# One block for convolution and scan, a rewritten drain, a shorter warm-up, and filler products on TensorE

## The chip, the cores and the metric

The kernel runs on one core of a Trainium2 chip. The metric is the device time of one execution in microseconds (us). Three runs of the kernel before took 1766.72 to 1769.69 us, median 1768.06 us. The engines are named as in the profile: PE is TensorE (PEld its weight loads), DVE is VectorE, ACT is ScalarE, POOL is GpSimd, SP is SyncE, which here issues every DMA.

## The reference, cut to what matters

The input is 16 images of 128 channels and 64 x 64 pixels. The computation has two parts that follow each other.

```
x = x + conv(ln_over_channels(x))       # 3x3, three bit planes, 8-bit input, rounded and clipped output
t = tokens(x)                           # 4096 tokens of 128 channels in each image
wx = ln(t) @ W.T
wx = (wx - mean) / sqrt(var + eps) * gamma + beta     # mean, var over all tokens of all images
for each token: y = sigmoid(wx + y @ V.T)             # y of the token before, zero at the start
out = t + y
```

The normalisation of wx needs the mean and variance over everything, so the recurrence can't start before the last wx is there.

## The kernel before, in words

**Part one (function phase1).** Work goes in 32 units of two slabs of 1024 pixels; four slabs are an image. For a unit, DVE, ACT and POOL normalise x (stats_x, normalise, dac), PE transposes it (transpose_q), and the three engines make six transformed planes (a fast 3x3 scheme with six components m0 to m5), each split in a high and a low f16 part (high on ACT, low on POOL). PE multiplies them with split weights: 3 bit planes x 6 components x 9 products of 128 x 512 for a unit, all from line 2514. DVE and ACT turn the component sums into outputs (difference_12, write_w0, write_y2 and so on), round, clip and add them (adc_clip, sum_1, sum_2, L1635 to L1645); ACT scales and adds the bias (scale_out, L812), POOL adds x (residual, L542), which gives t. Per 512 columns of t, PE transposes t (transpose_t, L2486), DVE takes its statistics (stats_t, L1650), PE multiplies by W (times_w, L2495), ACT normalises (w_normalise, L825), PE transposes back (transpose_w, L2502), ACT copies out (copy_wx, L834) and DVE takes sums for the global mean and variance (bn_tile, L1670). t and wx go to DRAM.

Each engine's order of instructions is written out by hand, call by call: units 0 to 3 one by one, units 4 to 23 as a loop of five rounds of four units, units 24 to 31 one by one. Units 0 to 3 share the transformation out over POOL, ACT and DVE (rows_apart, pair_34, inner_rows and others, constant FIRST = 4); later ones do it all on POOL (transform).

**The first products** need the weights, and these a power of two taken from the largest weight difference: POOL subtracts the raw weights (difference, L452), DVE reduces each part (largest), POOL takes the maximum over all partitions (partition_all_reduce, L456), DVE makes the scales (L1476 to L1485), ACT and DVE make the split weights (weights_high, weights_low).

**Between the parts** DVE aggregates 128 groups of sums (L2444), ACT takes a root and loads the table for the sigmoid (L1446, L1449), DVE makes scale and shift (L2446 to L2453). Then the block of instructions ends, all engines meet, and phase2 opens a second block.

**Part two (function phase2).** The 4096 tokens are cut into 32 chunks of 128 steps which run side by side (K = 32 columns for each of 16 images). Each chunk starts from zero with 16 warm-up steps over the end of the chunk before it (two windows of 8 steps, WARM = 2); then the state is shifted by one column on DVE (set_start, L3317 to L3320), and the 128 steps run, as 4 rounds of 4 windows. A step has four groups: one f32 product on PE (L3371, two records each), one DVE operation with wx and scale (L3299), one sigmoid on ACT (L3271). POOL adds y to t in halves of a window (L3254), and SP stores the window (L3194). All four wx windows and four t windows of 2 MB are refilled in each round: a wx window once its last step has been read (z_used), a t window once its store has landed (L3181). ACT may not begin a window before POOL has added the one two windows back. A check at the end compares the last states with those that the warm-up reached, with another partition_all_reduce (L3259); a difference above 2^-18 would repeat the whole scan. During part one, two warm-up windows and two wx windows of all but the last image are loaded early (prefetch), the last image's part after the barrier (L3168).

Of the kernel before, what the change touches and what calls it, by code (L numbers as in the profile page):

```python
# [4 lines left out]
IMAGES, CH, SIDE = 16, 128, 64  # L5
SLABS_PER_IMAGE = 4
SLABS = IMAGES * SLABS_PER_IMAGE
UNITS = SLABS // 2
# [17 lines left out]
           [("wx", 0, 0, "wx", 0), ("wx", 0, 1, "wx", 1)]  # L26


class Affine:


    def __init__(self, nc, stack):
# [5 lines left out]
        self.vt, self.mean_var, self.dev = sb("vt", CH), sb("mean_var", 2), sb("dev", 1)  # L38
        self.scale, self.shift, self.eps, self.unused = sb("scale", 1), sb("shift", 1), sb("eps", 1), sb("unused", 1)
# [4 lines left out]
class Windows:  # L44
# [3 lines left out]
    def __init__(self, nc, stack, t_dram, wx_dram):  # L48
# [6 lines left out]
        self.chip = {"kept": slots[0:WARM], "wx": slots[WARM:RING], "t": slots[RING:2 * RING]}  # L55
# [4 lines left out]
def metaformer(nc, x, x_tok, g_pos, g_neg, bias, input_factor, output_factor, w_ffn_t, v_t, gamma, beta,  # L60
# [3 lines left out]
    with stay:  # L64
# [6 lines left out]
               bn_sums, gamma_col, beta_col, windows, affine)  # L71
        phase2(nc, out, windows, affine)


def phase1(nc, x, x_tok, g_pos, g_neg, bias, input_factor, output_factor, w_ffn_t, v_t, gamma, beta,
           bn_sums, gamma_col, beta_col, windows, affine):
# [17 lines left out]
    FIRST = 4  # L94

    ctx = ExitStack()
    with ctx:
# [15 lines left out]
        def parts(flat):  # L113
# [30 lines left out]
        H1 = sb("H1", [CH, 2, COMPS, QUADS, KP], f16)  # L144
        L1 = sb("L1", [CH, 2, COMPS, QUADS, KP], f16)
        H, L = [H0, H1], [L0, L1]
        Uh = sb("Uh", [CH, COMPS, SETS, TAPS, CH], f16)
        Ul = sb("Ul", [CH, COMPS, SETS, TAPS, CH], f16)
# [22 lines left out]
        gall = sb("gall", [CH, TAPS])  # L171
# [8 lines left out]


        names = """x_loaded0 x_loaded1 x_tok_loaded0 x_tok_loaded1 consts_loaded factors_loaded g_loaded
            t_stored0 t_stored1 wx_stored0 wx_stored1
            ident_zero ident_set cen_set zeroed gall_ready setup_ready ident16_set kf_ready
# [7 lines left out]
            diff_ready t3_ready pq_ready o2_ready d4_ready m12_ready m34_ready m05_ready lo12 lo34 lo05 t_ready""".split()  # L192
# [17 lines left out]

        block = ctx.enter_context(nc.Block())
# [32 lines left out]
        def loop(eng, step):  # L244
            with eng.Fori(0, LOOPS) as i:
                for n in range(LOOP0, LOOP0 + 4):
                    step(Unit(n, i))

# [33 lines left out]
        def _(sp):  # L282
# [3 lines left out]
            def load_x_tok(u, h):  # L286
                sp.dma_start(x_tok_buf[:, h, :], x_tok[2 * u.n + h]).then_inc(s[f"x_tok_loaded{h}"], 16)
# [17 lines left out]
            def store_wx(u, h):  # L305
                sp.wait_ge(s["wx_copied"], u.count(4, 2 * h + 2))
                store(u, h, "wx", wx_buf, "wx_stored")
                if u.is_(UNITS - 2) and h == 1:
                    prefetch(0)
                    prefetch(1)  # L310
                if u.is_(UNITS - 1) and h == 0:
                    prefetch(2)
                    prefetch(3)

            def prefetch(n):
                if n == 0:
# [5 lines left out]
                    for name in ("lo12", "lo34", "lo05", "wide_ready", "q_ready"):  # L322
                        sp.wait_ge(s[name], SLABS)
                what, slab, u, bufs, slot = PREFETCH[n]
                sp.dma_start(windows.chip[bufs][slot][:, 0:IMAGES - 1].rearrange("c b j k -> c b (j k)"),
# [11 lines left out]
            sp.dma_start(g_all, g_pos.rearrange("c y n -> c (y n)")).then_inc(s["g_loaded"], 16)  # L337
            sp.dma_start(g_neg_all, g_neg.rearrange("c y n -> c (y n)")).then_inc(s["g_loaded"], 16)
            sp.dma_start(w_sb[:, :], w_ffn_t).then_inc(s["consts_loaded"], 16)
# [5 lines left out]
            next_x_tok(Unit(0), 0)  # L345
            next_x_tok(Unit(0), 1)
            next_x_tok(Unit(1), 0)
            next_x_tok(Unit(1), 1)
            first_x(0)
            first_x(1)  # L350
            next_x_tok(Unit(2), 0)
            next_x_tok(Unit(2), 1)
            next_x_tok(Unit(3), 0)
            store_t(Unit(0), 0)
            next_x_tok(Unit(3), 1)
# [4 lines left out]
            next_x_tok(Unit(5), 0)  # L360
            store_wx(Unit(0), 0)
            store_t(Unit(1), 1)
            next_x_tok(Unit(5), 1)
            next_x_tok(Unit(6), 0)
# [3066 lines left out]
```

## Time and profile before

| | us |
|---|---|
| median of three runs | 1768.06 |
| the profiled execution | 1771.95 |
| its span, first to last instruction | 1770.2 |
| first convolution product starts | 79.27 |
| last convolution product starts | 1489.50 |
| last operation of part one on wx sums starts (DVE L1670) | 1520.07 |
| first step of the scan on DVE (L3299) | 1530.62 |
| last y, from which the check starts (DVE L3342) | 1752.59 |

In the span PE is busy for 92%, DVE for 78%, ACT and POOL for 72% each. These shares are means over stages with different limits, so the stretches are to be read one by one. A time is counted from the first instruction of the execution. A busy time is the time covered by an engine's instructions; a group in brackets behind an instruction is the idle time just before it and the instruction that ended it. PEclk is the granted TensorE clock as a share of 2.4 GHz; 0.50 is 1.2 GHz.

### The profile page before, as it was taken

To read this page: it belongs to the slowest core of one execution; us is meant where nothing else is said; L and a number is where in the kernel's file an instruction comes from. 1 tells how busy PE (TensorE), PEld (TensorE's weight loads), DVE (VectorE), ACT (ScalarE), POOL (GpSimd) and SP (SyncE) were. 2 spreads that over 40 slices of the span, in tenths; PEclk is the share of its full clock that TensorE was granted. 3 is DMA by queue.
4 is the path that set the end of the run, shared out by engine and by line. 5 is a ranking of instruction groups with operands and counts; after the bars stand their busy time and mean duration, and the time that the engine had idled before them with its cause. 6 is when DMAs were issued, how large, how long until landed. Compare 5 with 4: busy or idle time off the path is not lost. (4 is left out here: it accounts for less than half of the span.)

```text
span 1770.2 us, 31964 instructions
## 1 busy us (share of the span) xinstructions
PE 1620.0 (92%) x8898; PEld 958.4 (54%) x8898; DVE 1383.3 (78%) x4036; ACT 1268.7 (72%) x2850; POOL 1272.4 (72%) x902
## 2 busy tenths in 40 slices
PE   0299989999999999999999999999999998699974
PEld 0044545555555555555555555555555555588764
DVE  7799987787878787878787878887977656688864
ACT  4477877777777777777777777767775555599874
POOL 4756988787888787878787878886969311058657
PEclk9999999999999999999999999999999999699987
DMA  3022332322333233222323223222222223989998
GB/s 143 12 74 70 108 108 96 96 98 95 99 101 100 95 98 96 96 97 96 96 96 98 96 96 96 96 84 96 96 72 72 72 92 114 364 335 419 429 411 332
DMA packets 94981, 240.68 MB, mean 136 GB/s; under 512 B 5712, under 2 KB 72016, under 8 KB 88400
## 3 DMA queue, kind: packets, MB, share of 16 engines
q1 hardware_dynamic: 94800, 238.57, 37.7%
q8 instruction: 76, 1.25, 0.3%
q14 instruction: 105, 0.86, 0.2%
HBM read 137.89 MB, written 100.66 MB: 135 GB/s over the span
## 5 line engine op out<-in xcount | busy, mean ns | idle before, releaser
L2514 PE MATMUL bank<-arena,Uh 128*128 128x512 f16 x1728 | 546.0, 384 | 36.3 <-POOL arena L536 30.1
L2514 PE MATMUL bank<-H,Uh 128*128 128x512 f16 x864 | 332.3, 385 | 2.0 <-DVE bank L1593 1.1
L2514 PE MATMUL bank<-H,Ul 128*128 128x512 f16 x864 | 332.1, 384 | 0.0
L2514 PE MATMUL bank<-arena,Ul 128*128 128x512 f16 x864 | 332.1, 384 | 0.0
L2514 PE MATMUL bank<-L,Uh 128*128 128x512 f16 x864 | 332.1, 384 | 0.0
L2514 PEld LDWEIGHTS bank<-arena,Uh 128*128 128x128 f16 x1728 | 169.4, 98 | 234.1 <-issue 35.0
L722 ACT ACTIVATE arena<-arena,nm_x,rk_x 128x128 int16<-128x128 f32 x512 | 203.9, 485 | 47.0 <-DVE nm_x L1544 40.0
L3371 PE MATMUL zp<-y_w,vt 128*128 128x128 f32 x1152 | 202.6, 327 | 29.6 <-ACT y_w L3271 17.2
L3254 POOL TENSOR_TENSOR arena<-arena,y_w 128x2048 f32<-128x2048 f32 x32 | 144.9, 4542 | 113.9 <-ACT y_w L3271 113.9
L542 POOL TENSOR_TENSOR arena<-arena 128x1024 f32<-128x1024 f32 x64 | 152.3, 2380 | 98.3 <-ACT arena L812 98.3
L3271 ACT ACTIVATE y_w<-z,shift 128x128 f32<-128x128 f32 x576 | 192.7, 396 | 33.5 <-DVE z L3299 16.0
L3371 PEld LDWEIGHTS zp<-y_w,vt 128*128 128x128 f32 x1152 | 177.4, 201 | 55.0 <-ACT y_w L3271 30.3
L1650 DVE BATCH_NORM_STATS2 st_t<-bank 128x6 f32<-128x128 f32 x512 | 113.5, 284 | 117.7 <-PE bank L2486 115.6
L536 POOL TENSOR_TENSOR L<-arena,H 128x448 f16<-128x448 f32 (+1 forms) x96 | 118.6, 1247 | 108.8 <-ACT H L763 108.6
L536 POOL TENSOR_TENSOR arena<-arena 128x448 f16<-128x448 f32 (+1 forms) x96 | 118.1, 1245 | 94.7 <-ACT arena L763 94.7
L825 ACT ACTIVATE arena<-bank,rs_t 128x128 f32<-128x128 f32 x512 | 145.3, 370 | 36.1 <-issue 26.2
L3299 DVE SCALAR_TENSOR_TENSOR z<-arena,scale,zp 128x128 f32<-128x128 f32 x384 | 121.0, 347 | 29.6 <-PE zp L3371 11.2
L2495 PE MATMUL bank<-wct,arena 128*128 128x128 f32 x1024 | 139.1, 280 | 4.9 <-ACT arena L825 4.9
L2514 PEld LDWEIGHTS bank<-L,Uh 128*128 128x128 f16 x864 | 84.7, 98 | 106.4 <-issue 1.1
L2495 PEld LDWEIGHTS bank<-wct,arena 128*128 128x128 f32 x1024 | 132.5, 196 | 16.9 <-issue 6.5
L498 POOL TENSOR_TENSOR arena<-arena 128x896 f32<-128x896 f32 (+1 forms) x56 | 133.5, 2384 | 5.1 <-DVE arena L1560 5.1
L2514 PEld LDWEIGHTS bank<-H,Uh 128*128 128x128 f16 x864 | 84.8, 98 | 90.7 <-DVE bank L1593 1.9
(118 smaller groups left out, 3251.1 us busy)
## 6 DMA issues: line engine op xcount, KB each, us to landing
arena<-in_x_tok SPq DMA_DIRECT2D x64, 512.0 KB, 3.4
arena<-in_x SPq DMA_DIRECT2D x64, 512.0 KB, 5.1
t_scratch<-arena SPq DMA_DIRECT2D x64, 512.0 KB, 3.8
wx_scratch<-arena SPq DMA_DIRECT2D x64, 512.0 KB, 3.1
arena<-t_scratch SPq DMA_DIRECT2D x16, 2048.0 KB, 14.9
out<-arena SPq DMA_DIRECT2D x16, 2048.0 KB, 17.9
wx_w<-wx_scratch SPq DMA_DIRECT2D x6, 2048.0 KB, 18.3
arena<-wx_scratch SPq DMA_DIRECT2D x6, 2048.0 KB, 14.9
```

Source lines behind the costliest of these rows:

```text
L498: nc.gpsimd.tensor_tensor(D[:, 0:n * 4 * K], wide[:, first + 2 * K:first + 2 * K + n * 4 * K], wide[:, first:first + n * 4 * K], ALU.subtr ...
L536: nc.gpsimd.tensor_tensor(L[u.image][there], F[here], H[u.image][there], ALU.subtract)\
L542: nc.gpsimd.tensor_tensor(t_buf[:, h, :], t_buf[:, h, :], x_buf[:, h, :], ALU.add)\
L722: last = nc.scalar.activation(q[:, tile_cols(k)], x_tok_buf[:, h, tile_cols(k)], ACT.Identity, bias=nm_x[:, h, k:k + 1], scale=rk_x[:, h, ...
L825: last = nc.scalar.activation(wn[:, t, k, :], wt_bank[:, tile_cols(k)], ACT.Copy, scale=rs_t[:, 2 * h + t, k:k + 1])
L1650: last = nc.vector.bn_stats(st_t[:, 2 * h + t, k, :], tw_bank[:, tile_cols(k)])
L2495: last = nc.tensor.matmul(wt_bank[:, tile_cols(k)], t_cols(h, t, k), wct[:, :], start=True, stop=True)
L2514: ins = nc.tensor.matmul(by_k(bank[u.pair(k)][:, :]), weights[:, c, g, tap, :], data, start=first and n == 0, stop=n == 3 * TAPS - 1, skip ...
L3254: last = nc.gpsimd.tensor_tensor(tt, tt, yy, ALU.add)
L3271: nc.scalar.activation(y_w[:, slot, g * GI:(g + 1) * GI, jj, :], z[:, g, jj % 2, :, :], ACT.Sigmoid, bias=shift[:, 0:1]).then_inc(y_ready[ ...
L3299: nc.vector.scalar_tensor_tensor(out=z[:, g, jj % 2, :, :], in0=wx[:, g * GI:(g + 1) * GI, jj, :], scalar=scale[:, 0:1], in1=cols(zp[g][jj ...
L3371: nc.tensor.matmul(cols(zp[g][jj % 2]), vt[:, :], prev_y(slot, jj, g), start=True, stop=True)\
```

## The change

The two parts become one block: phase1 makes an object Scan, whose instructions each engine runs right behind its own part one, without the meeting in between. The buffers H1, L1, Uh and Ul of part one now share memory with two wx windows and the y buffer of part two. All four wx windows and one t window (each without the last image) are loaded before the scan: four windows once unit 29's wx is stored, wx windows 2 and 3 after the last convolution product, t window 0 after the last t. The last image's part of the two warm-up windows is copied from the wx buffer on the chip instead of from DRAM. Unit 31's t is made by DVE in one operation on a copy of x to which POOL has added the bias. Unit 30's last steps stand among unit 31's products; unit 31 uses more PSUM banks. The sums of 120 groups are aggregated while the products run, the last 8 after them, and the two are combined by six small operations. The maximum over partitions goes through PE and DVE, in both places. Warm-up is 12 steps; the shift by one column is done by PE, which reads shifted columns. In the last window POOL adds 6 of the 8 steps, DVE the last two, and the store goes in two halves. The orders of all engines are new, in the written-out units and in the loop; unit 3 takes POOL's whole transformation (FIRST = 3), and unit 1's x is loaded without waiting. In the drain, products of the identity with itself are put between PE's instructions (17 + 4 + 4 + 3 + 2 + 5, and 24 before the scan); nobody reads them.

```diff
@@ prefetch list
-           [("wx", 0, 0, "wx", 0), ("wx", 0, 1, "wx", 1)]
+           [("wx", 0, n, "wx", n) for n in range(RING)] + [("t", 0, 0, "t", 0)]
+BESIDE_FROM = 2 * WARM
...
-               bn_sums, gamma_col, beta_col, windows, affine)
-        phase2(nc, out, windows, affine)
+               bn_sums, gamma_col, beta_col, windows, affine, out)
...
-    FIRST = 4
+    FIRST = 3
...
@@ SP, end of part one
+                if n == BESIDE_FROM:
+                    for name in ("M2_done", "M4_done", "m0_done", "m5_done"):
+                        sp.wait_ge(s[name], SETS * UNITS)
...
+            store_wx(Unit(29), 1)
+            prefetch(0)
+            prefetch(1)
+            prefetch(2)
+            prefetch(3)
+            store_t(Unit(30), 0)
...
+            store_wx(Unit(30), 1)
+            prefetch(4)
+            prefetch(5)
+            store_t(Unit(31), 0)
+            store_t(Unit(31), 1)
+            prefetch(6)
+            store_wx(Unit(31), 0)
+            store_wx(Unit(31), 1)
+
+            scan.last_kept(sp)
...
@@ POOL
-            def largest_of_all():
-                pool.wait_ge(s["gmax_ready"], TAPS)
-                nc.gpsimd.partition_all_reduce(gall[:, :], gmax[:, :], CH, bass.bass_isa.ReduceOp.max)\
-                    .then_inc(s["gall_ready"], 1)
...
+            def add_bias(u, h):
+
+                pool.wait_ge(s[f"x_loaded{h}"], u.count(16, 16))
+                pool.wait_ge(s["consts_loaded"], 16 * 4)
+                nc.gpsimd.tensor_scalar(x_buf[:, h, :], x_buf[:, h, :], bias_col[:, 0:1], None, ALU.add)\
+                    .then_inc(s["x_biased"], 1)
...
@@ DVE
+            def finish(u, h):
+
+                dve.wait_ge(s["sum2_done"], u.count(2, h + 1))
+                dve.wait_ge(s["x_biased"], h + 1)
...
+                nc.vector.scalar_tensor_tensor(out=t_buf[:, h, :], in0=y_slab(0, h), scalar=so_col[:, 0:1],
+                                               in1=x_buf[:, h, :], op0=ALU.mult, op1=ALU.add).then_inc(s["t_ready"], 1)
...
-            nc.vector.bn_aggr(mean_var[:, :], bn_sums[:, :, :].rearrange("p n s -> p (n s)")).then_inc(affine.params, 1)
+            nc.vector.bn_aggr(mean_last[:, :], bn_sums[:, MOST:2 * SLABS, :].rearrange("p n s -> p (n s)"))\
+                .then_inc(affine.link, 1)
...
@@ PE
+            def hold_clock(n):
+
+                pe.wait_ge(s["y0_rounded"], SETS * UNITS - 1)
+                for _ in range(n):
+                    nc.tensor.matmul(bank_a[Unit(UNITS - 1).pair(1)][:, 0:CH], ident[:, :], ident[:, :], start=True, stop=True)
...
+            m5(Unit(31), 2)
+            hold_clock(17)
+            transpose_t(Unit(31), 0, 0)
+            times_w(Unit(31), 0, 0)
+            times_w(Unit(31), 0, 1)
+            transpose_t(Unit(31), 0, 1)
+            hold_clock(4)
+            transpose_t(Unit(31), 1, 0)
+            t_read(Unit(29), 1, 1)
+            hold_clock(4)
+            transpose_w(Unit(31), 0, 0)
...
+            hold_clock(5)
+            transpose_w(Unit(31), 1, 1)
+            hold_clock(24)
+
+
+            pe.wait_ge(s["wx_copied"], 2 * SLABS)
+            scan.tensor(pe)
...
@@ scan
+        WARM_STEPS = 12
...
+        def last_kept(sp):
+
+            for n, (what, slab, u, bufs, slot) in enumerate(PREFETCH[:WARM]):
+                sp.dma_start(kept[slot][:, IMAGES - 1].rearrange("c j k -> c (j k)"),
+                             wx_buf[:, 1, u * WIN * K:(u + 1) * WIN * K]).then_inc(kept_in[slot], 16)
...
-                nc.vector.tensor_copy(ends[:, :, :], last_y).then_inc(ends_copied, 1)
-                dve.wait_ge(ends_copied, v + 1)
-                nc.vector.tensor_copy(last_y[:, :, 1:K], ends[:, :, 0:K - 1])
-                nc.vector.memset(last_y[:, :, 0:1], 0.0).then_inc(start_ready, 1)
...
+                        if chunk_start and jj == 0:
+
+                            zz, yy = cols(zp[g][0]), prev_y(slot, 0, g)
+                            nc.tensor.matmul(zz[:, :, 0], vt[:, :], zero_col[:, :], start=True, stop=True)
+                            nc.tensor.matmul(zz[:, :, 1:K], vt[:, :], yy[:, :, 0:K - 1], start=True, stop=True)\
+                                .then_inc(vy_ready[g], 1)
...
+                    nc.vector.tensor_tensor(tt, tt, y_w[:, (RING - 1) % 2, imgs, LATE, :], ALU.add).then_inc(added_late, 1)
```

## Rows read from the trace of the kernel before

**Rows 1.** Stretches: busy us of PE, PEld, DVE, ACT, POOL, then PEclk, DMA share, GB/s.
```profile
600.00:900.00 300.00, 298.62 (x1661) 165.45 (x1659) 235.85 (x710) 224.50 (x483) 245.08 (x193) 1.00 0.30 96
...
1489.85:1520.75 30.90, 19.32 (x97) 16.40 (x95) 13.52 (x56) 14.81 (x39) 4.71 (x2) 0.66 0.79 286
1520.75:1530.62 9.87, 1.51 (x7) 1.54 (x8) 4.77 (x8) 1.78 (x3) 0.00 (x0) 0.50 0.70 255
1530.62:1568.00 37.38, 34.83 (x192) 30.84 (x191) 31.88 (x100) 33.04 (x96) 4.53 (x1) 0.87 0.83 343
1568.00:1752.50 184.50, 166.31 (x958) 145.05 (x956) 150.48 (x480) 159.70 (x481) 134.17 (x30) 0.94 0.99 409
1752.50:1770.20 17.70, 0.00 (x0) 0.00 (x0) 2.58 (x3) 0.00 (x0) 6.57 (x3) 0.59 0.58 245
```

**Rows 2.** Timeline of POOL before the first product: start, us, instruction, idle before.
```profile
16.11 7.93 POOL L452 TENSOR_TENSOR arena<-arena 128x1152 f32<-128x1152 f32 x3 [2.17 <-DMA arena<-in_g_neg]
...
46.30 0.38 POOL L456 PARTITION_ALL_REDUCE gall<-gmax  x1 [6.02 <-ACT arena L741]
54.01 0.78 POOL L475 TENSOR_TENSOR arena<-arena 128x288 f32<-128x288 f32 x1 [7.32 <-issue]
```

**Rows 3.** Timeline of PE at the first products.
```profile
79.27 0.59 PE L2514 MATMUL bank<-arena,Uh 128*128 128x512 f16 x1 [29.03 <-POOL arena L536]
...
86.32 0.38 PE L2514 MATMUL bank<-arena,Uh 128*128 128x512 f16 x1 [1.06 <-POOL arena L536]
```

**Rows 4.** PE alone in an early stretch: busy us, PEclk, DMA share, GB/s.
```profile
230.00:280.00 50.00, 45.34 (x237) 0.93 0.28 96
```

**Rows 5.** Timeline of PE at the end of the convolution and in the drain.
```profile
1486.86 1.05 PE L2495 MATMUL bank<-wct,arena 128*128 128x128 f32 x8
1487.75 0.38 PE L2514 MATMUL bank<-H,Uh 128*128 128x512 f16 x1
...
1496.46 1.08 PE L2502 MATMUL bank<-ident,arena 128*128 128x128 f32 x4 [2.30 <-ACT arena L825]
```

**Rows 6.** Timeline of ACT, DVE and POOL in the drain.
```profile
1489.93 0.69 ACT L795 ACTIVATE arena<-bank,cs_col 128x512 int16<-128x512 f32 x1 [0.79 <-PE bank L2514]
...
1492.71 0.68 DVE L1645 TENSOR_TENSOR arena<-arena 128x1024 int16<-128x1024 int16 x1
...
1497.57 2.36 POOL L542 TENSOR_TENSOR arena<-arena 128x1024 f32<-128x1024 f32 x1 [0.47 <-ACT arena L812]
...
1506.84 1.15 ACT L825 ACTIVATE arena<-bank,rs_t 128x128 f32<-128x128 f32 x4 [1.16 <-PE bank L2495]
...
1507.65 0.89 DVE L1650 BATCH_NORM_STATS2 st_t<-bank 128x6 f32<-128x128 f32 x4 [1.24 <-PE bank L2486]
...
1508.99 0.30 ACT L817 ACTIVATE sd_t<-mv_t,eps_col 128x4 f32<-128x4 f32 x1 [1.00 <-DVE mv_t L1659]
...
1520.07 0.69 DVE L1670 BATCH_NORM_STATS2 bn_sums<-arena 128x6 f32<-128x512 f32 x1 [2.16 <-ACT arena L834]
...
1520.80 3.62 DVE L2444 BATCH_NORM_AGGREGATE mean_var<-bn_sums 128x2 f32<-128x768 f32 x1
```

**Rows 7.** Instructions by line: a DVE operation of 1024 columns with two inputs.
```profile
L1560 DVE SCALAR_TENSOR_TENSOR arena<-arena,bank 128x1024 f32<-128x1024 f32 x64 | 77.5, 1211 | 0.8 <-ACT arena L753 0.7
```

**Rows 8.** The chain that ended last: the last image's loads after the barrier.
```profile
1528.31 2.23 DMA arena<-wx_scratch
```

**Rows 9.** Timelines of SP, PE and POOL in the scan.
```profile
1567.99 0.36 SPq L3177 DMA_DIRECT2D arena<-wx_scratch  x1
...
1646.05 21.92 PE L3371 MATMUL zp<-y_w,vt 128*128 128x128 f32 x128 [0.25 <-ACT y_w L3271]
...
1740.29 18.39 POOL L3254 TENSOR_TENSOR arena<-arena,y_w 128x2048 f32<-128x2048 f32 x4 [0.98 <-ACT y_w L3271]
```

**Rows 10.** Waits of the DMA queue's own engine, SP: us in total, times, longest.
```profile
SPq L3224 <- DMA out<-arena: 7.5, 1, 7.5
SPq L432 <- DMA wx_scratch<-arena: 7.3, 1, 7.3
```

More of the change, by code:

```diff
@@ L649, in _ @@
             residual(Unit(24), 0)
+            residual(Unit(24), 1)
+            low(Unit(27), 1, "05")
             low(Unit(27), 1, "34")
-            low(Unit(27), 1, "05")
-            residual(Unit(24), 1)
             low(Unit(27), 1, "12")
@@ L679, in _ @@
             residual(Unit(27), 0)
+            residual(Unit(27), 1)
+            low(Unit(30), 1, "12")
             low(Unit(30), 1, "34")
-            residual(Unit(27), 1)
             low(Unit(30), 1, "05")
-            low(Unit(30), 1, "12")
             transform(Unit(31), 0)
@@ L697, in _ @@
             residual(Unit(30), 1)
-            residual(Unit(31), 0)
-            residual(Unit(31), 1)
+            add_bias(Unit(31), 0)
+            add_bias(Unit(31), 1)
+            scan.gpsimd(pool)
         @block.scalar
@@ L1028, in _ @@
[L1028 to L1040 removed]
+            scale_out(Unit(2), 0)
+            copy_sum(Unit(3), 1)
@@ new lines, in _ @@
+            std_x(Unit(7), 0)
+            w_normalise(Unit(1), 0, 1)
+            copy_wx(Unit(0), 1, 1)
+            std_t(Unit(1), 1, 0)
+            normalise(Unit(7), 0)
+            w_normalise(Unit(1), 1, 0)
+            high(Unit(5), 1, "12")
+            copy_wx(Unit(1), 0, 0)
+            scale_out(Unit(2), 1)
+            high(Unit(5), 1, "05")
+            round_y0(Unit(3), 0)
+            round_y3(Unit(3), 0)
+            square(Unit(6), 1)
+            high(Unit(5), 1, "34")
+            std_x(Unit(7), 1)
@@ new lines, in _ @@
+            copy_sum(Unit(29), 2)
+            std_t(Unit(28), 1, 1)
+            round_y3(Unit(29), 1)
+            w_normalise(Unit(28), 1, 1)
+            copy_wx(Unit(28), 0, 1)
+            copy_m1(Unit(30), 0)
+            copy_wx(Unit(28), 1, 0)
+            copy_wx(Unit(28), 1, 1)
+            copy_m3(Unit(30), 0)
+            round_y0(Unit(29), 2)
+            round_y12(Unit(29), 2)
+            round_y3(Unit(29), 2)
+            copy_sum(Unit(30), 0)
+            scale_out(Unit(29), 0)
@@ L3147, in prev_y @@
             return y_w[:, slot, imgs, jj - 1, :] if jj else y_w[:, 1 - slot, imgs, WIN - 1, :]
+        WARM_UP = [(n, WARM * WIN - WARM_STEPS if n == 0 else 0, WARM_STEPS - (WARM - n) * WIN) for n in range(WARM)]
         def cols(bank):
@@ L3247, in do_round @@
                     pool.wait_ge(t_in[u], (v * ROUNDS + r + 1) * 16 + t_extra[u])
-                    for half in range(2):
+                    last_window = isinstance(r, int) and r == ROUNDS - 1 and u == RING - 1
+                    for first, end in ((0, WIN // 2), (WIN // 2, WIN - 2 if last_window else WIN)):
                         for g in range(GROUPS):
-                            pool.wait_ge(y_ready[g], steps_before(v, r, u) + (half + 1) * (WIN // 2))
-                        steps = slice(half * (WIN // 2), (half + 1) * (WIN // 2))
+                            pool.wait_ge(y_ready[g], steps_before(v, r, u) + end)
+                        steps = slice(first, end)
                         tt, yy = t_w[u][:, :, steps, :], y_w[:, u % 2, :, steps, :]
@@ L3272, in window @@
                                              ACT.Sigmoid, bias=shift[:, 0:1]).then_inc(y_ready[g], 1)
-            for n in range(WARM):
-                window(n, n * WIN)
+            for n, first, n0 in WARM_UP:
+                window(n, n0, first)
             def do_round(v, r):
```

2803 lines of the change are left out of this document (1422 added, 1381 removed).

## The prediction

> **What bounds the kernel now.** I read the stretches first. In the middle of the convolution PE is busy for 298.62 of 300 us at full clock [rows 1]: there PE is the bound, and new orders can win next to nothing. Four other places hold time. First, PE waits until 79.27 us, at the end for POOL (29.03 us) [rows 3], and POOL's own list has two holes around the maximum over partitions, 6.02 us before it and 7.32 us after [rows 2]. Second, the early convolution has holes: in one stretch of 50 us PE is busy for 45.34 at a clock of 0.93 [rows 4]. Third, the drain after the last product, 1489.85 to 1520.75, has every engine below two thirds and the clock falling to 0.5; then follow 9.87 us to the first step of the scan [rows 1]. Fourth, the scan. 128 records, 16 steps, take 21.92 us [rows 9], so a step takes 1.37 us, in a stretch that starts with a short wait only; I use 1.365. From 1568 on the DMA share is 0.99 at 409 GB/s [rows 1]: from there the scan is bound by its transfers, not by PE (166.31 of 184.50 us busy).
>
> **The change, part by part.** All sums are made on the span of 1770.2 us. E is the end of the last convolution product, 1489.85 us before.
>
> *Start.* Without the maximum on POOL, its list loses 6.02 + 0.38 + 7.32 = 13.7 us [rows 2]. The replacement is two products of one row and some six DVE operations on one column, off POOL's list; POOL doesn't wait for it. The raw weights arrive later, since two transfers of 0.5 MB go ahead of or beside them: their 1 MB at the 409 GB/s of rows 1 takes 2.5 us, and the first subtraction, at 16.11 before [rows 2], starts near 18.3. POOL then has three subtractions (7.93 us) and 22 transformation steps up to the one that the first product needs. Before, from 16.11 to 79.27 are 63.2 us, of which 13.7 are the two holes and the maximum, and some 7 more are waits for ACT and DVE that the earlier x of unit 1 shortens. So the list is 42 to 50 us long, and the first product comes at 61 to 68; I take 64, a gain of 15. Bounds: 8 (all waits stay, and the weights that now stand behind POOL's steps on ACT come late) and 19.
>
> The Trainium skill, GPSIMD Engine Reference, section Instruction dispatch, puts the first call of a freshly loaded POOL routine at about 6 us of loading. The hole of 6.02 us agrees; but the trace has another of 7.32 us behind the call, which I read as the way back. By the page alone the start would gain 7 us less.
>
> *Early convolution.* A stretch like that in rows 4 loses 4.7 us to idle time and some 2 to the lower clock; with smaller holes beside it I put the whole at 13 us. The new orders may close or open holes: PE now asks for unit 2 some 15 us sooner, and unit 3's transformation is all POOL's. I take a gain of 4, between 13 (none left) and a loss of 8 (half of the earlier start is waited away).
>
> *Loop, units 4 to 23.* PE is 99.5% busy before [rows 1], so there is nothing to win; in the new order too each wait of PE has one to three components of nine products ahead of it. Zero, between -4 and +8.
>
> *Unit 30's last steps move in front of E.* Before, 16 transposes and 8 products of 128 columns of it stand behind E. Eight records of W products, 4 products, go from 1486.86 to the next start at 1487.75 [rows 5]: 0.89 us, so 0.2225 each; a transpose is half of it. That is 1.8 + 1.8 = 3.6 us more on PE before E. They, and the shorter distance between steps in the last unit, may make PE wait; 1.5 us, between 0 and 5.
>
> E comes at 1489.85 - 15 - 4 + 3.6 + 1.5 = 1476.
>
> *Drain.* Before, the last t is there at 1497.57 + 2.36 = 1499.9, 10.1 us behind E, after scale_out on ACT and POOL's residual [rows 6]. After: rounding 0.69, clip and two sums at 0.68 each [rows 6], then finish on DVE, 1.21 by the row of its size [rows 7]: 0.69 + 3 x 0.68 + 1.21 = 3.9 us for the first half of t, 5.2 for the second. The 17 filler products take 3.8 us and end as the first half is ready. Per tile of 512 columns a chain remains: transpose 0.44, statistics 0.89, means and reciprocal 0.6 (taken below the statistics), root 0.30, normalise 1.15, transpose 0.44, copy 0.69 (as the rounding, of the same 512 columns), sums 0.69 [rows 6], with signals about 6 us. Before, the tiles went one behind the other. Now a tile takes a turn of about 2.1 us on ACT (1.15 + 0.69 + 0.30) and as much on DVE, and with fillers on PE too. Start 3.9 + 6 + 3 more turns of 2.2 = 16.5; the last sums end at E + 17.4 by following it instruction by instruction (before: E + 30.9). Aggregating 8 groups instead of 128 takes under 0.5 us for 3.62 [rows 6], but a memset (0.5) and six small operations at about 0.2 come in. Scale and shift are ready at E + 20.6.
>
> *To the first step.* The barrier goes, and with it a wait for the last image, 2.23 us after its issue on an idle queue [rows 8]. What is late next: its copy from the chip's own buffer is issued at E + 18, behind prefetches of 2 MB and wx stores. The wx store in that place before took 7.3 us [rows 10]; so the copy lands between E + 20.3 (2.23 as on the idle queue) and E + 25; I take E + 22, since the prefetches stand 12 us ahead of it. The 24 fillers hold PE until E + 21.5. First step at E + 22, before E + 40.8.
>
> *Warm-up.* The first refill, of the first wx window, is issued at 1567.99 [rows 9], 37.4 us behind the first step: 24 steps, the shift, and a cold clock (0.87 in that stretch [rows 1]). After: 20 steps x 1.365 + 0.3 for the split first products = 27.6. The refill comes at E + 49.6 instead of E + 78.1: a gain of 28.5.
>
> *Transfer-bound part.* From the refill on 10 wx, 12 t windows and 16 stores remain, 38 x 2.097 = 79.7 MB, the same in both kernels, and at 409 GB/s 195 us. What was loaded sooner (two wx windows, one t) only shortens a phase that already ended before it. So from refill to end stays 202.2 us, but for the tail: POOL works four halves in a row for 18.39 us up to 1758.7, 6.1 behind the last y [rows 9]; in the last window its second half is halved (2.3 less), then DVE adds for 0.35 to 0.7 a group. The store, 7.5 us waited for [rows 10], starts about 2 us sooner. The second maximum goes, but it ran beside the store. Gain 2, between 0 and 4.
>
> Sum: 1770.2 - 15 - 4 + 5.1 - 28.5 - 2 = 1725.8 us of span. The profiled execution before took 1.75 more than its span, and the median is 3.9 under it: **1724 us**.
>
> **Rivals.**
> *Less of the start stays* (0.16). Nearly all that an earlier start brings is waited away while DVE, ACT and POOL make units 2 to 5. For it: POOL and DVE are busy for four fifths even in the steady part [rows 1], and the stretch of rows 4 shows such waits. Against: the steady unit holds them with little loss. Price: the start's 15 shrinks to 3 and the 4 go: 1740.
> *The clock falls in the drain all the same* (0.12). Before, it fell to 0.5 around a gap of 2.30 us [rows 5]; one late signal of that size between the fillers does it. Then PE's 12 us of work before the last transpose take nearly twice as long, the 24 fillers 5 more, and the first steps run cold: + 13, so 1737. Against: by my chain no gap exceeds 0.3 us.
> *More is won* (0.08). Early holes close altogether, and the queue runs at better than 409 GB/s: 13 - 4 = 9 and 3 more, 1712.
> *Slower than before* (0.04). The rewritten loop makes PE wait in each of its 20 units, POOL's two residuals now standing together ahead of the low parts that PE needs. From 46 / 20 = 2.3 us a unit on, everything else is eaten; at 3 us it takes 1784. Against: the steady stretch leaves POOL idle for 55 of 300 us [rows 1].
> *Twelve steps aren't enough*, the check repeats the scan, and the change doesn't do what it says (under 0.01): each repeat costs a scan of some 190 us. The slope of the sigmoid is at most 1/4 and V is orthogonal, so an error of at most 11.3 (128 channels) shrinks to 11.3 / 4^12 = 6.7e-7, under the 3.8e-6 allowed.
>
> **How the numbers follow.** The forecast has 0.60, with a range of its own of 1713 to 1736. The range for 8 in 10 takes in the first two rivals and most of the third: 1709 to 1743. What a measurement can tell from no change is 0.2%, 3.5 us. Faster: all but the slower rivals and a little for what I did not see, 0.94; within 0.2%, which needs the loop to lose just what the rest wins, 0.02; slower 0.04.
>
> **What would show it.** First product between 61 and 68 us; the stretches from there to 300 us with a clock of 1.00; last product at 1468 to 1484; last bn sums 17 us behind it; clock 1.00 through drain and warm-up; first step 22 us behind the last product; DMA share 0.99 from the first refill, and about 200 us from it to the end. It is wrong if the first refill is not 28 us nearer to the last product, or if the part behind it grows by what the earlier part won.

## The result: 1756.8 us, about a quarter of the gain that was forecast

The changed kernel takes 1756.81 us (median of 4 runs, 1755.85 to 1758.0), the kernel before 1768.76 beside it: ratio 0.9935, interval 0.9922 to 0.9948. Faster, but by 12 us and not 45; the time lies outside the range. The profiled execution has a span of 1754.6 us. Its five parts beside the forecast's:

| part | forecast | measured |
|---|---|---|
| start to first product | 64.0 | 74.3 |
| first product to E, the last product's end | 1412.0 | 1418.8 |
| E to the first scan step | 22.0 | 24.2 |
| first step to the first refill | 27.6 | 28.8 |
| first refill to the end | 200.2 | 208.5 |
| sum (us) | 1725.8 | 1754.6 |

These are the stretches after, the answer to [rows 1] (busy us of PE, PEld, DVE, ACT, POOL, then PEclk, DMA share, GB/s):

```profile
600.00:900.00 300.00, 298.20 (x1658) 166.13 (x1657) 248.03 (x732) 223.02 (x481) 257.84 (x191) 1.00 0.29 94
1200.00:1493.11 293.11, 289.00 (x1575) 159.17 (x1573) 218.79 (x543) 185.25 (x379) 171.71 (x126) 1.00 0.31 110
1493.11:1514.41 21.30, 20.82 (x183) 20.36 (x182) 14.87 (x60) 9.81 (x28) 0.00 (x0) 1.00 0.95 356
1514.41:1546.10 31.69, 28.98 (x175) 25.68 (x174) 25.87 (x81) 27.30 (x80) 5.14 (x2) 0.95 0.62 243
...
1578.60:1592.20 13.60, 5.62 (x27) 5.13 (x27) 3.66 (x13) 4.17 (x13) 4.49 (x1) 0.70 0.99 417
1600.00:1632.00 32.00, 31.84 (x188) 27.64 (x187) 30.03 (x95) 31.29 (x95) 27.22 (x6) 1.00 0.97 388
```

The drain does what was forecast: the granted clock is 1.00 up to the first step (third row), where it fell to 0.50 before. What is new is the stretch from 1578.60, a turn of the scan's rounds: PE is busy for 5.62 of 13.60 us. The timeline of all engines there:

```profile
1577.40 1.23 DVE L3449 SCALAR_TENSOR_TENSOR z<-side,scale,bank 128x128 f32<-128x128 f32 x4 [0.19 <-PE bank L3517]
...
1585.43 1.12 DVE L3449 SCALAR_TENSOR_TENSOR z<-arena,scale,bank 128x128 f32<-128x128 f32 x4 [6.80 <-issue]
1585.81 1.28 ACT L3416 ACTIVATE side<-z,shift 128x128 f32<-128x128 f32 x4 [6.75 <-DVE z L3449]
...
1586.27 3.41 PE L3517 MATMUL bank<-side,vt 128*128 128x128 f32 x14 [6.66 <-ACT side L3416]
...
1590.16 1.12 DVE L3449 SCALAR_TENSOR_TENSOR z<-arena,scale,bank 128x128 f32<-128x128 f32 x4 [1.86 <-issue]
...
1591.00 1.22 PE L3517 MATMUL bank<-side,vt 128*128 128x128 f32 x4 [1.32 <-ACT side L3416]
```

Read it backwards: PE waits for ACT, ACT for DVE, and DVE for nothing that the profile shows ("issue"), twice, just where its loop over the rounds jumps back. The next turn has the same pair (5.96 and 1.67 us of PE); before, the first turn cost PE 0.52 us, the two waits in these rows, and the second 0.42:

```profile
1600.48 1.29 PE L3371 MATMUL zp<-y_w,vt 128*128 128x128 f32 x8 [0.23 <-ACT y_w L3271]
1602.06 42.37 PE L3371 MATMUL zp<-y_w,vt 128*128 128x128 f32 x248 [0.29 <-ACT y_w L3271]
```

The queues after, from 1580 to 1584, show what moves meanwhile (packets, MB, share). q14 is a queue that carries instructions; that these are DVE's is read from the time alone. In the same place before there is no such line:

```profile
q14 instruction: 3, 0.02, 1.5%
```

The start after, from the timelines of POOL and PE, for [rows 2 and 3]: the maximum is gone, yet PE starts only 5 us sooner, and behind DVE's low weights, not POOL.

```profile
18.15 2.61 POOL L496 TENSOR_TENSOR arena<-arena 128x1152 f32<-128x1152 f32 x1 [14.48 <-DMA arena<-in_g_neg]
...
41.60 0.80 POOL L514 TENSOR_TENSOR arena<-arena 128x288 f32<-128x288 f32 x1 [3.79 <-issue]
...
67.81 4.71 POOL L575 TENSOR_TENSOR arena<-arena 128x448 f16<-128x448 f32 x3
```

```profile
74.27 20.23 PE L2618 MATMUL bank<-arena,side 128*128 128x512 f16 x81 [28.49 <-DVE side L1558]
```

And the first scan step, from DVE's timeline, where it takes the place of the row of [rows 8]: scale and shift are there at 1513.4 (E + 20.3, forecast 20.6), and DVE then waits for the copy of the last image.

```profile
1513.21 0.16 DVE L2538 TENSOR_TENSOR shift<-beta_col,shift 128x1 f32<-128x1 f32 x1
1517.28 1.12 DVE L3449 SCALAR_TENSOR_TENSOR z<-arena,scale,bank 128x128 f32<-128x128 f32 x4 [3.91 <-DMA arena<-arena]
```

### The profile page after: what moved, and what is told of

It reads as the page before. It is cut to its first block, busy times and chain, and to the rows that moved or that the text cites. A ratio compares the mean times of both kernels' runs of the same rounds, so it can differ in the third digit from the quotient of the medians.

```text
span 1754.6 us, 32012 instructions
## 1 busy us (share of the span) xinstructions
PE 1621.1 (92%) x8998; PEld 963.7 (55%) x8998; DVE 1419.0 (81%) x4029; ACT 1256.8 (72%) x2826; POOL 1319.7 (75%) x914
## 4 chain that ended last, share of the span: by engine, by line
PE 83%; issue 6%; DVE 5%; ACT 3%; POOL 1%; DMA 1%; DVEq 0%; SPq 0%; ACTq 0%; POOLq 0%
PE bank L2618 60%; PE bank L3517 9%; PE bank L2599 6%; PE bank L2606 3%; PE bank L2587 3%; PE bank L2568 1%; ACT arena L764 1%; DVE st_x L1569 1%; POOL arena L3394 0%; DMA arena<-arena 0%; DVE arena L1679 0%; DVE nm_x L1588 0%; POOL arena L504 0%; ACT side L3416 0%; DVE st_t L1704 0%
## 5 line engine op out<-in xcount | busy, mean ns | idle before, releaser
L2618 PE MATMUL bank<-arena,side 128*128 128x512 f16 x2592 | 601.2, 385 | 39.0 <-DVE side L1558 28.5
L2618 PE MATMUL bank<-side 128*128 128x512 f16 x2592 | 598.1, 384 | 4.3 <-ACT arena L831 3.1
L2618 PEld LDWEIGHTS bank<-arena,side 128*128 128x128 f16 x2592 | 252.1, 98 | 325.1 <-issue 37.9
L2618 PEld LDWEIGHTS bank<-side 128*128 128x128 f16 x2592 | 252.1, 98 | 284.6 <-ACT arena L831 3.6
L3517 PE MATMUL bank<-side,vt 128*128 128x128 f32 x1112 | 195.1, 328 | 25.5 <-ACT side L3416 25.1
L3416 ACT ACTIVATE side<-z,shift 128x128 f32<-128x128 f32 x560 | 189.1, 396 | 34.3 <-DVE z L3449 23.1
L3517 PEld LDWEIGHTS bank<-side,vt 128*128 128x128 f32 x1112 | 171.2, 201 | 49.3 <-ACT side L3416 30.3
L3394 POOL TENSOR_TENSOR arena<-arena,side 128x2048 f32<-128x2048 f32 (+1 forms) x32 | 142.5, 4466 | 63.2 <-ACT side L3416 42.2
L575 POOL TENSOR_TENSOR side<-arena,side 128x448 f16<-128x448 f32 (+1 forms) x96 | 122.6, 1302 | 61.2 <-ACT side L805 61.1
L1704 DVE BATCH_NORM_STATS2 st_t<-bank 128x6 f32<-128x128 f32 x512 | 113.6, 284 | 62.4 <-PE bank L2587 61.6
L3449 DVE SCALAR_TENSOR_TENSOR z<-arena,scale,bank 128x128 f32<-128x128 f32 x368 | 116.9, 347 | 41.3 <-issue 16.9
```

The lines of the kernel that those rows point to most:

```text
L575: nc.gpsimd.tensor_tensor(L[u.image][there], F[here], H[u.image][there], ALU.subtract)\
L2618: ins = nc.tensor.matmul(by_k(bank[u.pair(k)][:, :]), weights[:, c, g, tap, :], data, start=first and n == 0, stop=n == 3 * TAPS - 1, skip ...
L3394: last = nc.gpsimd.tensor_tensor(tt, tt, yy, ALU.add)
L3416: nc.scalar.activation(y_w[:, slot, g * GI:(g + 1) * GI, jj, :], z[:, g, jj % 2, :, :], ACT.Sigmoid, bias=shift[:, 0:1]).then_inc(y_ready[ ...
L3449: nc.vector.scalar_tensor_tensor(out=z[:, g, jj % 2, :, :], in0=wx[:, g * GI:(g + 1) * GI, jj, :], scalar=scale[:, 0:1], in1=cols(zp[g][jj ...
L3517: nc.tensor.matmul(cols(zp[g][jj % 2]), vt[:, :], prev_y(slot, jj, g), start=True, stop=True)\
```

## Experiments

Every ratio is to the kernel before, run beside it. "Refill to end" is that of each profile.

### The turns of the scan

**e1**, code shifted:

```
+            def passes(n):
+                for _ in range(n):
+                    dve.wait_ge(s["setup_ready"], 1)
...
+            passes(16)
             stats_t(Unit(30), 0, 1)
```

Calls with 16 and 15 stand at two more places of DVE's list, behind this one.

> The changed kernel with 47 waits more that pass at once, in DVE's list in the last two units of the convolution, where DVE has idle time. They do nothing but move the code of DVE's scan loop: its first instruction is then number 3807 of DVE's program, as in the kernel before, instead of 3760. Theory A (the new stalls at the turns of the scan's rounds are DVE's, fetching the code of its loop again at each jump back, because at its new place the loop of 429 instructions no longer fits what the engine holds): the stalls of 6.7, 1.3, 6.0 and 1.7 us of PE at the two turns shrink to under 0.5 each, as before; first refill to end falls from 208.5 to 199 to 204, and the time from 1756.8 to 1748 to 1753. Rival B (DVE waits there for something that the trace does not name, a transfer or another engine's loop): the stalls stay, time 1755 to 1759. Rival C (DVE's stalls go, but the transfers set the end of this part anyway): stalls gone, time 1755 to 1758, new waits for wx or t windows of the same sum.

1746.64 us, 0.9868 [0.9853, 0.9884]: 10 us faster than the changed kernel, by 47 waits that pass at once. Refill to end is 198.7. The waits of DVE in the scan (us in total, times, longest) have no "issue" any more, and a wait for a wx window is back, as before:

```profile
DVE z L3456 <- PE bank L3524: 13.3, 10, 6.0
DVE z L3456 <- DMA arena<-wx_scratch: 4.5, 1, 4.5
```

Theory A, with a little more than it forecast. Rival C holds for a part: taking away 15.6 us of stall on PE (6.66 + 1.32 + 5.96 + 1.67) won 10, and between 5 and 6 went into the waits that are back.

**e2** and **e6**, the kernel before with 128 and 81 such waits ahead of the scan's block:

> The kernel before, with 128 such waits in DVE's list, in places of the last units, the drain and the warm-up where DVE is idle: its scan loop starts at instruction 3935 instead of 3807. Theory A (place of the code): the kernel before now shows stalls like those of the changed one, some 5 to 7 and 1 to 2 us of PE at each of two turns of the rounds, 0.94 us in all until now; time +3 to +9 us on 1768.8, as a part is hidden by the transfers. Rival B (what stalls DVE comes from the change itself): turns stay under 0.5 us each, time within 2 us.

> The kernel before with 81 passing waits instead of e2's 128. e2 (loop at 3935) did not stall, nor did the kernel before and e1 (3807); the changed kernel did (3760). Instruction fetches of 8 KB, 128 instructions, would make 3807 and 3935 alike and 3760 different. Here the loop starts at 3888, which stands to a block of 128 as 3760 does, and to a block of 256 otherwise. Theory A (place in blocks of 128): stalls of 5 to 7 and 1 to 2 us appear at two turns of the rounds, with instruction packets in them; time +6 to +11 on 1769. Rival B (the place is not it; the changed kernel's stalls came from its own order or its one block, and e1's waits only moved the moment of the fetch): no stall, time within 2 us of before.

1767.14 us, 0.9990 [0.9982, 0.9999], and 1767.31, 0.9993 [0.9984, 1.0003]; no stalls in either. Both times theory A's forecast failed, and I took this to mean that the loop's place in DVE's program doesn't matter. The waits in both stand ahead of a jump, the one into the scan's own block, which the changed kernel no longer has; so the next run put them behind it. The conclusion was too quick, since the instruction numbers in these expectations count the waits of the source one by one; the trace has other numbers (behind e10).

**e9**, the waits behind that jump:

```
             dve.wait_ge(affine.affine_ready, 1)
+            for _ in range(208):
+                dve.wait_ge(affine.affine_ready, 1)
```

> The kernel before, with 208 passing waits inside the scan's own block of DVE's program, between its start and the warm-up, so that they stand behind the jump into that block (those of e2 and e6 stood ahead of it, and did nothing). The loop then starts 407 instructions behind the jump instead of 199. The changed kernel has no such jump: the last one before its scan loop is the back edge of the convolution's loop, 2711 instructions earlier; 407 and 2711 stand alike to blocks of 128 and of 256, as do 199 here and 2758 in e1. Theory A (what counts is the distance from the last jump, counted in fetch blocks): stalls of 5 to 7 and 1 to 2 us of PE at two turns of the rounds, with instruction packets in them; beside this the waits themselves may put the first step off by up to 8 us; time 1776 to 1790. Rival B (the distance doesn't matter; the changed kernel stalls for a reason of its own): no stalls at the turns, time 1768 to 1776 for the waits alone.

1783.49 us, 1.0079 [1.0055, 1.0102]. From DVE's timeline, both turns of the kernel before now stall:

```profile
1536.70 1.12 DVE L3301 SCALAR_TENSOR_TENSOR z<-arena,scale,zp 128x128 f32<-128x128 f32 x4 [9.70 <-issue]
...
1612.08 0.35 DVE L3301 SCALAR_TENSOR_TENSOR z<-arena,scale,zp 128x128 f32<-128x128 f32 x1 [5.64 <-issue]
1616.79 1.12 DVE L3301 SCALAR_TENSOR_TENSOR z<-arena,scale,zp 128x128 f32<-128x128 f32 x4 [4.36 <-issue]
1666.25 0.35 DVE L3301 SCALAR_TENSOR_TENSOR z<-arena,scale,zp 128x128 f32<-128x128 f32 x1 [5.46 <-issue]
1671.24 1.12 DVE L3301 SCALAR_TENSOR_TENSOR z<-arena,scale,zp 128x128 f32<-128x128 f32 x4 [4.64 <-issue]
```

The first row is the 208 waits themselves. In the trace two of them make one record, and there is one every 98 ns (the row's 49/50/50 are the least, the median and the longest duration in ns):

```profile
L3292 DVEq EVENT_SEMAPHORE  x103: 49/50/50, 1526.4 to 1536.4; - x103
```

They put the first step at E + 49.5 instead of E + 40.8 [rows 1]; that is 8.7 of the 15.9 us lost. The 20.1 us of stalls lengthen refill to end by 5.6 (207.8 against 202.2). So moving the code alone brings the stalls into the kernel before, too. The reason that I gave, the distance from the last jump, doesn't hold, as the records below show; that the forecast came true with 208 waits was luck.

**e10**, the changed kernel with 58, 58 and 59 waits in e1's three places:

> The changed kernel with 175 waits instead of e1's 47, at the same places: 128 instructions further. Theory A1 (the engine holds some blocks of 128): no stalls at the turns, as in e1; time as e1 or up to 6 more for the waits: 1746 to 1753. Theory A2 (two blocks of 256): stalls as in the changed kernel, 1755 to 1763. Rival B (any delay in DVE's list does it, not the place): no stalls either; A1 and B are told apart by e9.

1748.87 us, 0.9886 [0.9865, 0.9907], no "issue" among DVE's waits, refill to end 199.3. That the stalls stay away is what was forecast, but again on wrong counts.

**What the traces count.** The expectations give DVE's loop 429 instructions. In DVE's trace one turn of it is 291 records, because most waits ride on an operation and the others go two to a record. Counted by records from the start of DVE's program, each loop once, the scan loop begins here:

| kernel | first record of the loop | stalls at the turns |
|---|---|---|
| before | 2515 | none |
| changed, e3, e4, e5 | 2478 | at both |
| e1, e7, e8, e11 | 2502 | none |
| e6 | 2556 | none |
| e10 | 2566 | none |
| e2 | 2579 | none |
| e9 | 2619 | at both |

Each turn that stalls does so twice: ahead of the loop's first record, and again ahead of record 17 behind it in the changed kernel, of record 4 behind it in e9. That is record 2495 and record 2623 of the program, 128 apart. With bounds there and at every 128 records, the loop touches four blocks in the kernels that stall and three in all others. So the place in DVE's program, e1's theory A, fits every run, e2 and e6 included: their 64 and 41 records moved the loop to places where it touches three blocks. The distance from the last jump ahead of the loop doesn't fit: that jump is 1135 records ahead in the changed kernel and 233 in e9, so the second stalls, 1152 and 237 behind it, would be 915 records apart, which is no multiple of 128. Blocks of 256 have no bounds 128 apart. The queue agrees: from 1580 to 1686, over both turns, q14 carries 12 packets of 8 KB in the changed kernel and 1 in e1.

That the loop's place decides is shown by e1 and e9; the blocks are worked out from the stalls of two traces and fit all the places above, and no run was made to test them.

**e12**, see below, writes DVE's three rounds out without a jump: no stalls at the turns either.

The Trainium skill, Runtime: NRT & Kernel Launch, Instruction fetch mechanics, says that most engines hold two lines of 16 KiB, 256 instructions each, that they fetch on in sequence, and that a taken branch out of that window waits for a transfer. The stall at the jump, with instruction packets in it, agrees. The line size doesn't: the second stalls are 128 records apart, and q14's packets are 8 KB each (111 packets, 0.91 MB in the whole execution).

### The start

**e3**, DVE and ACT:

```
             sum_taps(2)
-            inner_rows(Unit(1), 0)
             scales()
...
+            cubic(Unit(1), 1)
+            weights_low(1)
             sum_taps(5)
...
+            inner_rows(Unit(1), 0)
             weights_low(3)
...
```

ACT makes the weights' high parts earlier and in another order.

> The changed kernel with another order on DVE and ACT at the start: the scales right behind the second sum of taps, ahead of the inner rows of unit 1; the weights 1, 3, 2 and 4 ahead of the pairs of unit 1. Theory A (DVE's and ACT's lists, not POOL's, set the first product at 74.3): it comes at 58 to 64, which is what was predicted (64), and E moves by as much: 1479 to 1484 instead of 1493, time 1743 to 1748. Rival B (the first product comes sooner, but POOL, busy for 89 of 100 us from 100 to 300, sets the pace of units 1 to 3): new holes of 8 to 14 us before 200 us, E at 1489 to 1494, time 1753 to 1758. Rival C (contention on DVE stays, the weights come as late): first product at 70 to 75.

1756.02 us, 0.9929 [0.9917, 0.9942]: no change, rival C by its number and not by its reason. The weights were ready at 62.4, and the first product's wait now names POOL:

```profile
73.62 20.78 PE L2618 MATMUL bank<-arena,side 128*128 128x512 f16 x81 [28.97 <-POOL arena L575]
```

In the changed kernel two lists were late: DVE's weights at 74.2, and POOL's last needed part at 71.1, the middle one of the three low parts in the row of 67.81 above:

```profile
69.87 1.24 POOL L575 TENSOR_TENSOR arena<-arena 128x576 f16<-128x576 f32 x1
```

The releaser named only the last. In e3 this part came at 73.5, 2.4 us later, with a longer wait for ACT and longer operations on POOL, and that used up the earlier weights. The product waits for the parts 34 of all four half slabs, units 0 and 1, and just ahead of the last of them POOL makes three steps that it doesn't need.

**e5**, POOL's list (and ACT's):

```
             low(Unit(1), 0, "34")
-            low(Unit(1), 0, "05")
             pair_34(Unit(1), 1)
-            pair_05(Unit(1), 1)
-            low(Unit(1), 0, "12")
             low(Unit(1), 1, "34")
...
```

> The changed kernel with a new order of the start on three engines. e3 had the weights at hand 12 us sooner and still started at 73.6, behind POOL's step L575: the first product needs the parts 34 of both units 0 and 1. Here POOL makes these first (pair 34 of unit 1 and its low part ahead of three steps that the first product doesn't need), ACT's doubles and fourfolds of unit 0 stand ahead of a normalisation (POOL waited 3.8 us for them), and DVE and ACT keep e3's early scales and weights. Theory A (POOL's list alone sets the start): first product at 62 to 68 instead of 74.3. Then for E: theory A1 (an earlier start is passed on): E earlier by 6 to 11, time 1746 to 1751. Theory A2 (POOL, DVE and ACT set the pace of units 1 to 4, an earlier start is waited away): the holes of PE before 300 us, 11 us now, grow by about as much as the start gains, E at 1489 to 1494, time 1753 to 1758. Rival B (DVE and POOL slow each other in any order): first product at 71 to 75, time within 2 of 1756.

1754.84 us, 0.9919 [0.9905, 0.9932]. PE's timeline:

```profile
67.75 4.00 PE L2618 MATMUL bank<-arena,side 128*128 128x512 f16 x9 [22.57 <-POOL arena L575]
72.81 5.88 PE L2618 MATMUL bank<-arena,side 128*128 128x512 f16 x18 [1.07 <-POOL arena L575]
79.34 12.06 PE L2618 MATMUL bank<-arena,side 128*128 128x512 f16 x54 [0.65 <-ACT arena L810]
102.45 4.14 PE L2618 MATMUL bank<-arena,side 128*128 128x512 f16 x18 [0.24 <-ACT arena L815]
```

The first product comes 6.5 us sooner than in the changed kernel and 5.9 sooner than in e3. That is the gain of POOL's order, ACT's order and e3's order together; they were not tried apart. About half of it is lost at once, in the two waits and in slow first products. The other 3.1 us arrive in this execution: the same holes follow, each 3.1 us sooner (102.45 for 105.54, E 1489.99 for 1493.11). But E of kernels with the changed kernel's start scatters from 1491.8 (e11) to 1495.0 (e1), and e8 and e12, with e5's order, have 1492.2 and 1492.1. So A1, with less to pass on: some 2 us. On the clock it is 2 us, inside the intervals.

### The drain

**e4**, no fillers:

```
-                for _ in range(n):
+                for _ in range(0):
                     nc.tensor.matmul(bank_a[...][:, 0:CH], ident[:, :], ident[:, :], start=True, stop=True)
```

> The changed kernel without the 59 products that nobody reads (their places in the order and their wait stay). Theory A (they keep TensorE's granted clock at 1.00 between the last product and the scan, and that is worth time): the granted clock falls between E and E + 21 as it did before (0.83, 0.66, 0.50), E to first scan step grows from 24.2 to 26 to 29 us and the 12 steps of warm-up by 1 to 3 us; time +3 to +7. Rival B (the chain of the drain runs over ACT, DVE and a transfer, and PE has slack there): clock falls, E to first step stays within 1 us of 24.2, time within 2 us of 1756.8. Rival C (the fillers stand in the way): time -1 to -3.

1756.84 us, 0.9932 [0.9920, 0.9944]: as with them, rival B. The granted clock falls to 0.84 over the drain, but the first step comes at E + 23.3, and it still waits for the copy of the last image.

**e7**, POOL copies it (with e1's waits, and 16 fillers at the end instead of 24):

```
-                sp.dma_start(kept[slot][:, IMAGES - 1].rearrange("c j k -> c (j k)"),
-                             wx_buf[:, 1, ...]).then_inc(kept_in[slot], 16)
+                nc.gpsimd.tensor_copy(kept[slot][:, IMAGES - 1].rearrange("c j k -> c (j k)"),
+                                      wx_buf[:, 1, ...]).then_inc(kept_in[slot], 16)
```

> e1 (code shifted), and the last image of the two kept windows is copied by POOL, two copies of 256 columns, instead of by two transfers; the last 24 fillers are 16. Theory A (the first scan step waits for that transfer, 3.9 us on DVE, not for the fillers or the clock; and from the first refill to the end the transfers fix the time): first step at E + 21 to 22 instead of 24.2, refill and end 2 to 4 us sooner than e1's 1746.6: 1743 to 1745. Rival B (something else is as late: scale and shift, POOL's start): first step at E + 23.5 to 24.5, time 1746 to 1747. Rival C (steps sooner, but the first rounds then wait for wx or t windows): refill sooner, end unchanged, 1746 to 1747.

1742.41 us, 0.9847 [0.9833, 0.9860]: 4.2 us under e1, which has the same E within 1.0 us. The first step starts at E + 20.3, right behind the shift, and the refill at E + 48.6; refill to end is 198.1. Theory A.

**e11**, e7 without fillers:

> e7 without the filler products. In e4 they were worth nothing, with the first step waiting for the transfer of the last image anyway (last sums at E + 18.9 without, E + 17.5 with them). Theory A (with that transfer gone, the drain's chain over PE sets the first step, and the clock is worth time): first step at E + 22 to 23 instead of 21.0, the 12 steps of warm-up 0.5 to 1.5 us longer; time 2 to 4 more than e7's 1742.4. Rival B (the chain runs over ACT and DVE alone): the same as e7 within 1 us. Rival C (what is lost is taken back by the transfers later): refill 2 us later, end within 1 us.

1745.98 us, 0.9874 [0.9851, 0.9897]. First step at E + 23.7, refill at E + 53.1, both later than in e7, by 3.4 and 4.5. The stretches of the two, E to first step and on to the refill, e7 first:

```profile
1494.03:1514.32 20.29, 19.81 (x174) 19.34 (x173) 14.86 (x61) 9.13 (x27) 0.74 (x2) 1.00 0.95 356
1514.32:1542.64 28.32, 27.51 (x168) 23.88 (x167) 25.05 (x81) 26.62 (x82) 5.14 (x2) 1.00 0.71 276
```

```profile
1491.84:1515.53 23.69, 13.48 (x73) 11.82 (x72) 15.00 (x61) 9.24 (x27) 0.74 (x2) 0.77 0.91 338
1515.53:1544.93 29.40, 28.35 (x165) 25.43 (x166) 26.03 (x81) 28.03 (x82) 5.16 (x2) 0.89 0.60 238
```

Theory A by the profiles, with a first step slightly later than its bounds; the times' intervals still overlap, and E of e11 is 2.2 us sooner by scatter. The fillers are worth some 4 us, but only where nothing else is as late; in the changed kernel they bought nothing.

### Together

**e8**, e1, e5 and e7:

> e1, e5 and e7 together. If their gains add (each sits in another stretch, and the end of each stretch starts the next): 1756.8 - 10.2 (e1), less e5's gain (0 to 11), less e7's over e1 (0 to 4): 1732 to 1747. If an earlier end of the convolution is eaten by the transfers of the scan, it is not under e7's time by more than 2.

1739.65 us, 0.9837 [0.9822, 0.9853]: the fastest, 17 us under the changed kernel; e5's part of it, 2.8 us against e7, is within the intervals. E is 1.9 us sooner than in e7, refill to end 1.3 longer.

**e12**, e8 with DVE's rounds written out instead of the waits:

```
-                with dve.Fori(0, ROUNDS - 1) as r:
-                    for u in range(RING):
-                        do_window(v, r, u)
+                if isinstance(v, int):
+                    for r in range(ROUNDS - 1):
+                        for u in range(RING):
+                            do_window(v, r, u)
+                else:
...
```

> e8, but the three rounds of DVE's scan loop are written out one behind the other, without a jump, instead of the 47 waits. Theory A (the stalls are jumps back to code that has to be fetched again; code that runs straight on is fetched in time): no stalls at the turns, time as e8, 1737 to 1742. Rival B (the longer code is fetched late too, while the transfers of the scan keep the DMA queues busy): new stalls of 1 to 4 us, marked issue, every 128 or 256 instructions, time 1743 to 1760.

1745.1 us, 0.9860 [0.9838, 0.9882]: no stalls at the turns, as theory A says, but the time lies in rival B's range, and refill to end is 202.7 where e8 has 199.4. The intervals overlap, and DVE's waits name no "issue" in the scan; whether unrolling costs anything is open.

## Why the prediction missed

**The direction and the drain were right.** Predicted step by step and met: last t (E + 4.2, forecast 3.9, first half), the last sums (E + 17.5, forecast 17.4), scale and shift, the clock at 1.00. Unit 30's steps ahead of E cost PE 3.6 us: busy time from first product to E rose from 1393.4 to 1397.0.

**Refill to end, 8.3 us over: the step that failed.** The prediction's "from refill to end stays 202.2 us, but for the tail" took for granted that a loop whose text is unchanged runs unchanged. The change put other instructions ahead of the loop, so that it begins at record 2478 of DVE's program instead of 2515 and touches a block of 128 more; DVE then stalls 6.8 and 1.9 us at the first turn and much the same at the second. Where the loop touches three blocks the part takes 198.7 (e1), 198.1 (e7) and 199.3 (e10), just under the forecast 200.2, so the sum by transfers fits. Where it touches four it takes 207.2 (e3), 208.0 (e4), 209.3 (e5) and 208.5. This step isn't the whole miss: without the stalls e1 takes 1746.64 us and still lies above the range, by the start and the convolution. No rival of mine was this one: "the part behind it grows by what the earlier part won" was named as what would make me wrong, with transfers in mind.

**The start, 10.3 us over.** The two holes did go, the first subtraction came at 18.15 as forecast (18.3). But "the list is 42 to 50 us long" was mis-sized: it measured 53.0 us, from 18.15 to the needed low part at 71.1, and DVE's low weights, ready at 74.2, add another 3.1. The steps were counted rightly from POOL's rows before, and they ran longer. The 3.79 us ahead of 41.60 are a part of it: with ACT's doubles moved up (e5) this wait is gone, though waits of 2.84 us for ACT and 1.88 us for DVE stand in its place. The start's gain of 5.0 us lies outside its own bounds, 8 to 19; these held a case of late weights on ACT, and that the weights on DVE and POOL's list were both late shows only in e3 and e5.

**The convolution, 6.8 over.** PE's idle time from first product to E is 21.8 us, 17.2 before. Up to 300 us it is 11.0 (11.6 before, where I took 4 off), from there to 1200 6.7 (5.5), and then 4.1 (none; I took 1.5), 3.9 of that behind ACT's copy (L810) in three waits between 1210 and 1331; in the last two units, for which the 1.5 were meant, there is none. The rival "less of the start stays" had the size nearly right (first product and early holes 13.6 short of the forecast, its price 16). Its mechanism isn't what the changed kernel shows: little of the start came because the first product was late, and not by waits behind it, whose sum stayed as it was (11.0 for 11.6). In e5, which starts earlier, about half was lost in waits and slow first products.

**E to the refill, 3.4 over.** The copy of the last image, forecast at E + 20.3 to 25 and taken as 22, landed at E + 24.2; a term that was mis-sized within its bounds. The clock rival fell: 1.00. Twelve steps were enough.

## What to carry to other kernels

A loop of several hundred instructions on one engine can have a price at its jump back that depends on where its code lies in that engine's program; an edit anywhere ahead of it in the list moves it. Count in the trace's records, not in the source's calls. Look at each turn of a loop in the profile after for waits marked "issue" with instruction packets in them, and try a few passing waits or an unrolled loop before looking for a cause in the work. A releaser names only the last of what is late: ask what stands just behind it before costing its removal, for an order as for a filler.

## What was not expected of the hardware

A jump back cost DVE 6.8 and then 1.9 us in the changed kernel, and 5.6 and 4.4 in e9, with the DMA queues of the changed kernel at a share of 0.99 meanwhile; where the loop touched a block of 128 records fewer, DVE's waits show no such stall. Waits that pass at once cost DVE 98 ns for a record of two (e9). The first nine products of e5 took 4.00 us, against 2.16 for nine at 107.42, with a granted clock shown as 1.00; why was not tried. POOL's low part of 128x576 took from 1.2 to 2.4 us in the start; what sets the difference was not tried.
